# One opening block for a four-layer graph kernel: degree by column-of-ones matmuls, one scaled matrix, weight and adjacency transposes moved into later stages

### Which function is being tuned?

```python
def reference(x, adj, ...):
    for layer in (gcn_batchnorm, gcn_lstm, diffusion, slconv):   # L0, L1, L2, L3
        h = maximum(layernorm(x), 0)
        x = x + layer(h, adj)
    return x

# L0: A = adj + I; deg = A.sum(0) + A.sum(1) - diagonal(A); dinv = rsqrt(deg)
#     A_hat = A * dinv[:, None] * dinv[None, :]
#     out = batchnorm(relu(batchnorm(A_hat @ h @ W1.T + b1)) @ W2.T + b2)      (statistics over all rows)
# L1: h = relu(adj @ (h @ Wg0 + bg0)); h = relu(adj @ (h @ Wg1 + bg1))
#     for p in 1..4: an LSTM (Wih[p-1], Whh[p-1]) over windows of p rows; the last row of each window is replaced
# L2: 8 Euler steps of h += (alph/2 * (adj @ h - h) + h @ w_eff - h + x0) / 8, alph = sigmoid(alpha_train)
# L3: W = adj * adj; relu(W @ h @ W1) -> relu(W @ . @ W2) -> W @ . @ W3
```

### Which lines change?

- The opening block and layer 0's loop become one block. adj is loaded once, by four row tiles, straight into its own place, and x follows in five loads, each with its own semaphore; the LSTM weights come last.
- The degree's column sums are matmuls with a one-column right side; the scaled matrix is dinv * (adj + I), scaled on one side and transposed. The other factor, dinv by rows of the features, goes into layer 0's layer norm: rstd is multiplied by dinv (one more VectorE instruction for each pair). 24 transposes of the identity come first on TensorE.
- The eleven transposes and splits of the LSTM weights and of adj move into the W2 block, one beside each of its first batches ("job"); that block's loops are unrolled.
- The block of layer 3's matrix goes away: adj is squared by GpSimd early in layer 2, and in layer 2's last group its transposes, splits, the weights' splits and the first aggregation of layer 3 are done.
- The first four transposes of layer 2 are issued at the end of the LSTM block; within the LSTM, at the first step of a turn, the tanh of the prior cell comes earlier on ScalarE and the prior h comes before the new cell on VectorE. Layer 2 takes PSUM banks 0 to 3 for H and three for the powers.
- The sigmoid of alpha moves to the end of layer 1's loop.

```diff
-            A = H1[:, 0, 0:NT]
...
+            AG = [sb2(c, f"AG{s}", [P, N]) for s in range(2)]
+            As = H1[:, 0, 0:NT]
...
+            WARM = 24
...
-                sp.dma_start(A, d["adj"].rearrange("(t p) n -> p t n", p=P)).then_inc(s_A, 16)
-                load_x(0).then_inc(s_x0, 16)
+                for t in range(NT):
+                    sp.dma_start(adj[:, t], d["adj"][t * P:(t + 1) * P, :]).then_inc(s_A[t], 16)
+                def load_x(k, b, n):
+                    sp.dma_start(X[:, b:b + n], d["x"][b:b + n].rearrange("b (t p) f -> p b t f", p=P)).then_inc(s_x[k], 16)
+                load_x(0, 0, 2)
...
+                load_x(1, 2, 2)
                 for q in range(1, QUADS):
-                    load_x(q).then_inc(s_x, 16)
...
+                    load_x(1 + q, 4 * q, 4)
+                sp.dma_start(wih_raw[:], d["L1_gnn_Wih"].rearrange("l (g p) k -> p l g k", p=P)).then_inc(s_lw, 16)
+                sp.dma_start(whh_raw[:], d["L1_gnn_Whh"][1:SKIPS].rearrange("l (g p) k -> p l g k", p=P)).then_inc(s_lw, 16)
+                sp.dma_start(w_n[:], d["L2_gnn_w"]).then_inc(s_lw, 16)
+                sp.dma_start(fc_n[:], d["L2_gnn_fc_in_w"]).then_inc(s_lw, 16)
+                sp.wait_ge(s_lw, 64)
...
+                for t in range(NT):
+                    pool.wait_ge(s_A[t], 16)
+                    nc.gpsimd.affine_select(out=A_offdiag[:, t], in_=adj[:, t, t * P:(t + 1) * P], compare_op=ALU.not_equal, fill=0.0,
+                                            base=0, pattern=[[-1, P]], channel_multiplier=1).then_inc(s_off, 1)
+                t = NT - 1
+                pool.wait_ge(s_dinv, 2)
+                nc.gpsimd.tensor_scalar(diag_add[:], ident[:], dinv[:, t:t + 1], None, ALU.mult).then_inc(s_rd, 1)
+                nc.gpsimd.tensor_scalar(As[:, t], adj[:, t], dinv[:, t:t + 1], None, ALU.mult).then_inc(s_rd, 1)
+                pool.wait_ge(s_rd, 2)
+                blk = As[:, t, t * P:(t + 1) * P]
+                nc.gpsimd.tensor_tensor(blk, blk, diag_add[:], ALU.add).then_inc(s_diag, 1)
+                ln_split(nc.gpsimd, ln, 0, 0)
+                for t in range(NT):
+                    nc.gpsimd.tensor_scalar(rowsum_diag[:, t], ident[:], rowsum[:, t:t + 1], None, ALU.mult).then_inc(s_rd, 1)
                 pool.wait_ge(s_wg, 2)
                 nc.gpsimd.tensor_tensor(Wg0[:, 1], wgn[:, 0], as_f32(Wg0[:, 0]), ALU.subtract)
                 nc.gpsimd.tensor_tensor(Wg1[1][:], wgn[:, 1], as_f32(Wg1[0][:]), ALU.subtract)
-                ln_split(nc.gpsimd, ln, 0, 0)
+                ln_split(pool, ln, 0, 1, s_agg, 1)
...
+                for n in range(WARM):
+                    nc.tensor.transpose(bank[7][:, 0:P], ident[:], ident[:])
+                for t in range(NT):
+                    pe.wait_ge(s_A[t], 16)
+                    pe.wait_ge(s_off, t + 1)
+                    for u in range(NT):
+                        rows_t = A_offdiag[:, t] if u == t else adj[:, t, u * P:(u + 1) * P]
+                        last = nc.tensor.matmul(bank[u][:, 0:1], rows_t, ones[:, 0:1], start=(t == 0), stop=(t == NT - 1))
+                        if t == NT - 1:
+                            last.then_inc(s_col, 1)
+                pe.wait_ge(s_w1n, 16)
+                for i in range(C1):
+                    last = nc.tensor.transpose(bank[4][:, i * P:(i + 1) * P], w1n[:, i], ident[:])
+                last.then_inc(s_tr, 1)
+                pe.wait_ge(s_deg, NT)
+                pe.wait_ge(s_diag, NT)
                 for u in range(NT):
                     for t in range(NT):
-                        last = nc.tensor.transpose(bank[u][:, t * P:(t + 1) * P], A[:, t, u * P:(u + 1) * P], ident[:])
...
+                        last = nc.tensor.transpose(bank[u][:, t * P:(t + 1) * P], As[:, t, u * P:(u + 1) * P], ident[:])
                     last.then_inc(s_AhT, 1)
-                pe.wait_ge(s_lw, 32)
...
+                pe.wait_ge(s_w, 64)
+                for i in range(C1):
+                    last = nc.tensor.transpose(bank[5][:, i * P:(i + 1) * P], w2n[:, i * P:(i + 1) * P], ident[:])
+                last.then_inc(s_tr, 1)
+                pe.wait_ge(s_vec, 16 * 12)
+                nc.tensor.transpose(bank[6][:, 0:NVEC], vrows[:], ident[0:NVEC, 0:NVEC]).then_inc(s_vecT, 1)
...
+                pe.wait_ge(ln.ready[0], 2)
+                pe.wait_ge(s_Ahlo, NT)
                 agg(0, 0)
                 agg(0, 1)
+                pe.wait_ge(s_rd, 2 + NT)
+                nc.tensor.matmul(bank[7][:, 0:D], ones[0:1, :], bg0_row[:], start=True, stop=True)
+                pe.wait_ge(s_vecs, 1)
+                for t in range(NT):
+                    last = nc.tensor.matmul(bank[6][:, t * P:(t + 1) * P], ones[:], rowsum_diag[:, t], start=True, stop=True)
+                last.then_inc(s_bc, 1)
+                pe.wait_ge(s_wlo, 2)
...
+                act.wait_ge(s_const, 4)
+                nc.scalar.activation(bn_std[:, 0:1], eps_col[:], ACT.Sqrt)
+                act.wait_ge(s_deg, NT)
+                nc.scalar.activation(dstd[:], deg[:], ACT.Sqrt).then_inc(s_dstd, 1)
+                act.wait_ge(s_tr, 1)
+                nc.scalar.activation(W1T[0][:], bank[4][:, 0:C1 * P], ACT.Copy).then_inc(s_whi, 1)
+                for u in range(NT):
+                    act.wait_ge(s_AhT, u + 1)
+                    nc.scalar.activation(AhT[0][:, u], bank[u][:], ACT.Copy).then_inc(s_Ahhi, 1)
+                ln_std(act, ln, 0)
+                ln_apply(act, ln, 0, 0)
+                ln_apply(act, ln, 1, 0)
+                act.wait_ge(s_tr, 2)
+                nc.scalar.activation(W2T[:].rearrange("p c d -> p (c d)"), bank[5][:, 0:C1 * P], ACT.Copy).then_inc(s_whi, 1)
+                act.wait_ge(s_w, 64)
+                nc.scalar.activation(Wg0[:, 0], wgn[:, 0], ACT.Copy).then_inc(s_wg, 1)
+                nc.scalar.activation(Wg1[0][:], wgn[:, 1], ACT.Copy).then_inc(s_wg, 1)
...
+                for t in range(NT):
+                    dve.wait_ge(s_A[t], 16)
+                    nc.vector.tensor_reduce(rowsum[:, t:t + 1], adj[:, t], AX.X, ALU.add).then_inc(s_row, 1)
+                dve.wait_ge(s_row, NT)
+                for u in range(NT):
+                    dve.wait_ge(s_col, u + 1)
+                    nc.vector.scalar_tensor_tensor(out=deg[:, u:u + 1], in0=rowsum[:, u:u + 1], scalar=1.0, in1=bank[u][:, 0:1],
+                                                   op0=ALU.add, op1=ALU.add).then_inc(s_deg, 1)
+                dve.wait_ge(s_dstd, 1)
+                for s in range(2):
+                    nc.vector.reciprocal(dinv2[:, s], dstd[:]).then_inc(s_dinv, 1)
+                dve.wait_ge(s_dinv, 2)
+                for t in range(NT - 1):
+                    nc.vector.tensor_scalar(As[:, t], adj[:, t], dinv[:, t:t + 1], None, ALU.mult).then_inc(s_rows, 1)
+                for t in range(NT - 1):
+                    dve.wait_ge(s_rows, t + 1)
+                    blk = As[:, t, t * P:(t + 1) * P]
+                    nc.vector.scalar_tensor_tensor(out=blk, in0=ident[:], scalar=dinv[:, t:t + 1], in1=blk,
+                                                   op0=ALU.mult, op1=ALU.add).then_inc(s_diag, 1)
+                dve.wait_ge(s_x[0], 16)
+                ln_first_stats(dve, ln)
+                dve.wait_ge(s_whi, 1)
+                nc.vector.tensor_tensor(W1T[1][:], bank[4][:, 0:C1 * P], as_f32(W1T[0][:]), ALU.subtract).then_inc(s_wlo, 1)
+                ln_rstd(dve, ln, 0)
+                for u in range(NT):
+                    dve.wait_ge(s_Ahhi, u + 1)
+                    nc.vector.tensor_tensor(AhT[1][:, u], bank[u][:], as_f32(AhT[0][:, u]), ALU.subtract).then_inc(s_Ahlo, 1)
+                dve.wait_ge(s_vecT, 1)
+                nc.vector.tensor_copy(vec[:], bank[6][:, 0:NVEC]).then_inc(s_vecs, 1)
+                ln_split(nc.vector, ln, 1, 0)
+                dve.wait_ge(s_x[1], 16)
+                ln_stats(dve, ln, 1)
+                ln_rstd(dve, ln, 1)
...
+                dve.wait_ge(s_x[2], 16)
                 ln_stats(dve, ln, 2)
                 agg_lo(0, 1)
+                dve.wait_ge(s_whi, 2)
+                dve.wait_ge(s_vecs, 1)
+                a, b = rows["bih"][0], rows["bhh"][0]
+                nc.vector.tensor_tensor(lstm_bias[:], vec[:, a:a + 4 * SKIPS], vec[:, b:b + 4 * SKIPS], ALU.add).then_inc(s_wlo, 1)
+                dve.wait_ge(s_bc, 1)
+                for t in range(NT):
+                    nc.vector.tensor_scalar(bias_g0[:, t], bank[7][:, 0:D], rowsum[:, t:t + 1], None, ALU.mult)
+                nc.vector.tensor_scalar(bias_g1[:], bank[6][:], col("bg1"), None, ALU.mult)
+                dve.wait_ge(s_x[3], 16)
+                dve.wait_ge(s_x[4], 16)
...
+            def job_bank(k):
+                return bank[4 + k % 4]
+            def job(k):
+                if k < SKIPS:
+                    return [wih_raw[:, k, g] for g in range(GATES)], WihT[0][:, k], WihT[1][:, k]
+                if k < 2 * SKIPS - 1:
```

(139 more changed lines are left out.)

314 lines of the change are left out of this document (107 added, 207 removed).

### Where does the old version spend its time?

The page is one execution under the profiler, slowest core; times in us unless marked ns, Lnnn a source line. Parts: engine busy times, 40 slices in busy tenths (PEclk is TensorE's granted clock), DMA queues, the critical chain, the costliest instruction groups (busy, mean ns, idle before and its releaser), DMA issues. The chain is left out here.

```text
span 1240.7 us, 16556 instructions
## 1 busy us (share of the span) xinstructions
PE 1166.7 (94%) x5524; PEld 975.1 (79%) x5524; DVE 692.5 (56%) x1576; ACT 571.2 (46%) x1071; POOL 338.0 (27%) x372
## 2 busy tenths in 40 slices
PE   5898789998999999989999999998699999999998
PEld 4684468877777998778888989887588888888886
DVE  6775767756766777766644534544444334343332
ACT  4787655547876766651321222311153244244231
POOL 1340022268649995401220222211011001001000
PEclk9898999999999999989999999998799999999999
DMA  9000000000000000000000000000000100100101
GB/s 259 30 1 0 0 1 0 1 1 1 1 1 1 1 1 1 1 35 1 1 1 0 0 0 0 0 1 1 30 1 1 34 0 0 34 0 0 34 1 34
DMA packets 15804, 15.75 MB, mean 13 GB/s; under 512 B 1117, under 2 KB 10890, under 8 KB 15754
## 3 DMA queue, kind: packets, MB, share of 16 engines
q1 hardware_dynamic: 14520, 14.70, 3.9%
q10 hardware_dynamic: 1234, 0.40, 0.1%
HBM read 10.90 MB, written 4.19 MB: 12 GB/s over the span
## 5 line engine op out<-in xcount | busy, mean ns | idle before, releaser
L174 POOL CAST HN_hi<-XN 128x512 fp32r<-128x512 f32 x61 | 37.3, 611 | 681.2 <-ACT XN L166 511.7
L1172 ACT ACTIVATE bank<-bank,lstm_bias 128x512 f32<-128x512 f32 (+1 forms) x180 | 108.3, 611 | 48.4 <-PE bank L58 47.1
L166 ACT ACTIVATE XN<-X,shift,rstd 128x128 f32 (+1 forms) x256 | 104.9, 483 | 4.3 <-DVE shift L158 4.3
L56 PE MATMUL bank<-lstm_x_hi,WihT_hi 128*128 128x512 f32 (+1 forms) x252 | 95.5, 379 | 9.3 <-DVE H L1216 5.3
L57 PE MATMUL bank<-lstm_x_lo,WihT_hi 128*128 128x512 f32 (+1 forms) x252 | 93.2, 370 | 0.0
L58 PE MATMUL bank<-lstm_x_hi,WihT_lo 128*128 128x512 f32 (+1 forms) x252 | 93.0, 369 | 0.0
L1063 POOL TENSOR_TENSOR lstm_x_lo<-H,lstm_x_hi 128x512 fp32r<-128x512 f32 (+1 forms) x72 | 90.7, 1259 | 5.8
L176 POOL TENSOR_TENSOR HN_lo<-XN,HN_hi 128x512 fp32r<-128x512 f32 x61 | 78.9, 1293 | 4.9
L1061 POOL CAST lstm_x_hi<-H 128x512 fp32r<-128x512 f32 (+1 forms) x72 | 53.1, 737 | 56.4 <-PE bank L58 45.3
L1899 DVE SCALAR_TENSOR_TENSOR H_lo<-bank,H_hi 128x512 fp32r<-128x512 f32 x64 | 44.3, 692 | 42.8 <-ACT H_hi L1825 42.7
L1519 DVE TENSOR_TENSOR H<-bank,bias_w 128x384 f32<-128x384 f32 x64 | 35.7, 558 | 57.7 <-PE bank L58 57.7
(11 more groups left out here) (309 smaller groups left out, 3308.2 us busy)
## 6 DMA issues: line engine op xcount, KB each, us to landing
out_dram<-X SPq DMA_DIRECT2D x16, 256.0 KB, 2.3
adj<-adj_dram SPq DMA_DIRECT2D x2, 1024.0 KB, 7.7
H<-adj_dram SPq DMA_DIRECT2D x1, 1024.0 KB, 6.2
w2f<-L_gnn_W_dram SPq DMA_DIRECT2D x1, 512.0 KB, 4.0
w3f<-L_gnn_W_dram SPq DMA_DIRECT2D x1, 256.0 KB, 4.3
w1n<-L_gnn_W_dram ACTq DMA_DIRECT2D x1, 128.0 KB
w2n<-L_gnn_W_dram ACTq DMA_DIRECT2D x1, 128.0 KB
wgn<-L_gnn_Wg_dram ACTq DMA_DIRECT2D x2, 64.0 KB
```

The costliest lines, as they stand in the source:

```text
L56: nc.tensor.matmul(out, w[0], m[0], start=first, stop=False)
L166: last = nc.scalar.activation(XN[s][:, t], X[:, bass.ds(2 * of + s, 1), t].rearrange("p a f -> p (a f)"), ACT.Relu, bias=shift[:, s, t:t + ...
L1172: nc.scalar.activation(out[:, 0:w.CC], bank[4 * s + g][:, 0:w.CC], ACT.Tanh if g == G_ else ACT.Sigmoid, bias=lstm_bias[:, 4 * (w.p - 1) + ...
```

### How fast was the old version?

| | |
|---|---|
| median of 3 runs | 1243.81 us (1242.18 to 1244.7) |
| profiled execution, its own time | 1242.77 us |
| its span in the profile | 1240.7 us |
| TensorE matmul busy (PE) | 1166.7 us, 94% |
| VectorE busy (DVE) | 692.5 us, 56% |
| ScalarE busy (ACT) | 571.2 us, 46% |
| GpSimd busy (POOL) | 338.0 us, 27% |
| mean granted TensorE clock | 0.977 |
| TensorE busy, in tenths, 40 slices of 31 us | 5898789998999999989999999998699999999998 |
| memory traffic in the first slice | 259 GB/s |
| one 128x512 high part on ACT, low part on DVE | 0.60 us, 0.69 us |

### What happened to the run time?

Faster: a run takes 1.7% less time than it did.

The changed kernel takes 1222.72 us (median of 4 runs, 1220.89 to 1223.34) against 1244.26 us for the kernel before in the same runs: a ratio of 0.9826, with a 95% interval of 0.9808 to 0.9844. The profiled span went from 1240.7 to 1221.2 us.

What follows compares the result with a forecast made beforehand. The prediction took TensorE (94% busy) to bound the kernel, with waits where the change acts. Its terms: 1243.8 - 12 (opening) + 5.5 (W2 block) - 9 (layer 3's matrix) - 4 (LSTM) = 1224 us, range 1214 to 1233.

Steps and rivals of the forecast that it cites:

- The opening: Start of the kernel: first aggregation near 21 us, first W1 product near 31; a gain of about 12 us.
- The W2 block: Eleven batches of this block lengthen by about 0.6 us each, a warmer start gives some back; loss about 5.5 us.
- warmer start: W2 block: a warmer start gives back some of the lengthening of eleven batches; no size of its own stated.
- Layer 3's matrix: Between layers 2 and 3: the stage begins near 885.5 us; a gain of about 9 us.
- layer 2 would end about 2.5 us later: End of layer 2: some 2.5 us later by one aggregation of 12 matmuls, as the transposes fill a wait.
- The 8.8 us from layer 3's first statistics to its first GH copy: Start of layer 3: this stretch remains 8.8 us, since the next pair's layer norm sets it.
- The LSTM and layer 2's start: LSTM and its end: early transposes and the new order of tanh and h together save about 4 us.
- The new order: Within the LSTM: the changed order of tanh and h saves about 2 us, called uncertain.
- the early transposes: End of the LSTM: transposes issued early there save about 2 us.
- The strongest way to the other side: LSTM cell delayed over 10 us in all, W2 block grows 14 us: 1244 to 1246 us; chance of slower 0.03.

### Why was the prediction right on the total and wrong on its terms?

The forecast was 1224 us, between 1214 and 1233; the kernel takes 1222.7 us. The sum hit because terms that were too large and too small cancelled, and several effects were not in it at all: a slower loop of layer 3, 2 us lost in layer 1, and stretches at the lower clock that some traces have and others have not. That the total agrees to 1.3 us is luck.

**Main cause.** The kernel gets faster because TensorE waits less, not because it works less: it is busy 1170.2 us against 1166.7, and idle 51.0 against 74.0. Half of the gain of 21.5 us comes with taking eleven transposes with their splits out of the chain in front of layer 0's first aggregation: with them put back alone the kernel took 1233.7 us, 11.0 more. In the traces some 6 of these are the longer chain (the first W1 product 7.4 us later, the W2 block 1.5 shorter); about 5 go with stretches at the lower clock, of which it is not shown that the jobs' place causes them. Layer 3's matrix made inside layer 2's last group is the second part: with its block put back alone it took 1227.4 us, 4.6 more. The LSTM's order is the third: undone alone, 1224.2 us, 1.4 more, which the spread of the runs does not clear (the trace shows 2.8 in the LSTM itself). With all three undone it took 1240.0 us, against 1244.3 before the change. The last 4 us or so belong to what was not undone (degree by columns, one scaled matrix, one block instead of two, layer 2's early transposes), or to the clock; they were not taken apart.

**The opening, forecast 12 us earlier: 8.6.** The step that failed was to put the first aggregation near 21 us and with it the first W1 product near 31. They are at 24.09 and 34.64: the 10 us between the two were right, the chain ahead of them takes 3 us more. The forecast named that chain's links but added no times up for them, and had none for GpSimd. TensorE stands idle 3.74 us before the transposes of the scaled matrix, for GpSimd's row tile (one scaling of 128x512 took 1.71 us there, and the tile is ready at 14.76 us, VectorE's three at 14.02). It stands idle 4.83 us before the first aggregation, whose last 1.95 us are GpSimd's high and low part of the layer norm (21.98 to 23.93). Ahead of them ScalarE takes the layer norm's root behind the four high copies, at 19.09, although the statistics were ready at 16.36. So most of the layer norm follows the copies and does not run beside them. What another order would give was not tried. The first matmuls are then at 0.63 us instead of 0.40, at 1.2 GHz, as they were before the change.

**The W2 block, forecast 5.5 us longer: 1.1.** I priced each of the eleven moved transposes with its split (a job) as if VectorE's and ScalarE's copies lengthened its batch by 0.6 us, eleven times. TensorE set the rhythm instead: a batch with a job takes 2.16 us against 1.72, VectorE's 1.98 us for it fit, and only seven jobs lie between products, 7 x 0.44 = 3.1 us. The four others stand in a wait of 4.9 us that was there before. The products behind them run at a granted clock of 0.93 from 101.7 to 107.3 us, where before they started at 0.50 (110.18 to 113) and so lost some 2 us (29.84 us for 16 batches, 27.5 at 1.72 each). The forecast had named this "warmer start"; its 5.5 leaves about 1 us for it (11 x 0.6 = 6.6).

**Layer 3's matrix, forecast 9 us: 8.1 against the kernel with the block put back alone, 14.3 in the traces before and after.** The size was right, and so was the step that layer 2 would end about 2.5 us later for the additional aggregation: its last sum into X starts at 867.78, and at 865.37 with the block put back alone. The 8.8 us from layer 3's first statistics to its first GH copy, forecast to remain, are 6.9 (870.23 to 877.14). What the forecast had not seen is that the kernel before lost time to the clock there. TensorE waited 2.92 and 2.17 us in layer 2's last group and ran at 1.2 GHz behind each wait (granted clock 0.50 from 852 to 856 us, 0.60 from 868.7 to 873). The transposes and the aggregation now stand in these waits; 1.18 and 1.48 us of them are left, and from 840.8 to 867.8 us the clock is 1.00. That the shorter waits did this is not shown: the kernel with the block put back alone has both waits in full and a clock of 1.00 behind them, and the kernel with all three parts undone has them too and ran at the lower clock behind the first alone. So the 6.2 us between 14.3 and 8.1 are not the merge's. The Trainium skill ("TensorE: Matmul & The Clock Gate", section "Why this matters for your kernels") advises against idle gaps between bursts of matmuls, as TensorE falls back to the lower clock behind them; the trace of the kernel before agrees, with the numbers above, and that of the kernel with the block put back alone does not.

**Layer 3's loop, forecast unchanged: 6.6 us slower.** This is the step that was missing. The loop's code is the same, but two of its tiles, WqT and H2 (the operand beside W3s), start elsewhere in SBUF. A matmul of WqT with GH, 389 ns before, takes 397 ns. With an unused tile of 160 bytes ahead of them, which brings the starts from 480 to 320 bytes past a multiple of 512 as before, they are at 389 ns again and the whole kernel takes 1213.1 us, 9.6 less; with 32 bytes (448) they take 393 ns and the kernel 1221.3. From the first matmul of WqT with GH to the last matmul with WqT this is 4.8 us (334.1 against 329.3). A stretch at the lower clock in the last group (granted clock 0.51 from 1204.9 to 1208.3), which the trace of the kernel before doesn't have, is 1.7 more. The pad's other 4.8 us are not this loop's: 2.9 are layer 2's, whose tiles PT and Z1 the change had not moved. So the merge of the block is worth some 8 us and gave back nearly half of it by where it put the tiles.

**The LSTM and layer 2's start, forecast 4 us: 6.8.** The new order gave 2.9 us in the LSTM (2 forecast) and its undoing took 2.8 of them back in the trace: TensorE's waits for h on VectorE are 0.8 us in sum where they were 5.3. Between the LSTM's last h and layer 2's first sum with bias_w the changed kernel gains 3.9 more, where I had put 2 for the early transposes. That term was too large and the rest is the clock: the stretch takes 52.0 us before, at a granted clock of 0.90, and 48.1 now, at 0.96. The kernel with the eleven transposes back in the opening keeps the early transposes, has 0.90 there as well, and takes 51.2. From these three an estimate: 0.8 us for the early transposes, 3.1 for the clock. What sets the clock there is open; the kernel with three parts undone has 0.96 and takes 47.9.

**Layer 1, not in the forecast: 2 us lost.** The sigmoid of alpha now sits at the end of its loop, with a table load of 1.28 us on ScalarE; TensorE waits 1.04 us behind it for a low part. About 0.9 more (an estimate from the granted clock of the two traces) is lost at the lower clock at the loop's start. No run undid this.

The strongest way to the other side (the LSTM's cell delayed, the W2 block bound by VectorE) did not come about: the LSTM became 2.9 us shorter, and TensorE, not VectorE, set the W2 block's rhythm.

### What carries over to other kernels?

Preparation for a later stage that stands in front of the first product costs its whole chain, here 6 us for eleven jobs by the traces; between products that TensorE itself bounds it cost its TensorE time (0.44 us a job), and in a wait of TensorE nothing. When a change moves tiles, compare the median of untouched matmuls in both traces, class by class: a few ns on each are microseconds in a loop, and one unused tile can bring them back. Before a gain between two traces is put down to the change, compare the granted clock of the stretch: undoing one part at a time gave 8.1 us where the traces before and after gave 14.3. Compare by marks from stage to stage: a total that agrees with a forecast doesn't say that its terms do.

### What did the runs show of the hardware that was not expected?

- The time of a float32r matmul of 128*128 on 128x512 can depend on where an operand starts in SBUF. For WqT with GH it is 389 ns with WqT's start 320 bytes past a multiple of 512, 393 at 448, 397 at 480, with nothing changed but a pad; GH starts at 320 each time. The offset is not the whole rule: layer 2's matmuls of PT_hi with Z_hi, with PT at 480 before and after the change, have a median of 389 ns in the one trace and 397 in the other. Whether a relation between operands decides, and what other starts would give, stays open. The Trainium skill ("SBUF — State Buffer", section "Operand start alignment") lets an fp32 operand start at any multiple of 4 bytes, a rule on legality and not on speed; the three starts here all keep it.
- Stretches at 1.2 GHz after waits of 2 to 3 us come and go between kernels with the same code at that place: behind the wait of 2.92 us the granted clock was 0.50 in the kernel before, and in the kernel with layer 3's block put back the same group had the same wait and a clock of 1.00. A difference of some us between two traces can be this alone: up to layer 3's first GH copy the traces before and after differ by 14.3 us, and the block's merge accounts for 8.1 of them.
- It happens without a change of code too: with an unused tile of 32 bytes in SBUF the first W1 products ran at a granted clock of 0.73 where the changed kernel has 1.00, and layer 0's loop took 63.3 us instead of 61.8.
